# Cross-attention and routed feed-forward on eight cores: x turned raw, W_q centred by a product, and the deviation moved into the exponential

## Chip, cores and metric

The kernel runs on the 8 cores of one Trainium2 chip, each with its own share of the queries, and without any exchange between cores. The metric is the device time of the slowest core in microseconds. The median of 3 runs of the kernel before is 37.39 us (37.31 to 37.43).

## The reference

One layer: cross-attention with 16 heads of 8 on a layer-normed x, then a feed-forward part of 32 routed experts and a shared one. What the change touches is the first half:

```python
x = x + xattn(_layernorm(x), ctx, ctx, mask, w_q, w_k, w_v, w_o, b_o)
# _layernorm: (x - mean) / sqrt(var + 1e-5)
Q, K, V = query @ w_q.T, key @ w_k.T, value @ w_v.T      # split in 16 heads of 8
scores = Q K^T / sqrt(8); scores = where(mask == 0, -1e9, scores)
out = softmax(scores) @ V;  return out @ w_o.T + b_o
x = x + ffn(_layernorm(x), ...)                          # 8 of 32 experts, and a shared one
```

x is 4 x 256 x 128, ctx the same, and all is float32.

## The kernel before

**Tiling.** A core holds 128 queries (one per partition) of one batch element and all 256 keys. The 16 heads go in 8 units of 2 heads (`UNITS`, `UH`); the scores of a unit, 128 queries x 2 x 256 keys, fill one PSUM bank. Four units are computed in one batch, since a product of 8 rows of head dimension takes only a group of 32 rows of the array: `q_placed` holds q with zeros everywhere but in one head's rows of each group, so that four products run beside each other.

**Order.** The instruction streams of the five engines are written by hand (`nc.Block`), each in program order, with semaphores between them. There is no scheduler.

**The start.** SyncE (SP) issues the loads of x, mask, v_in (W_v, W_o and the router's weights), the rows of b_o and the router's bias, and three large weights. ScalarE (ACT) issues k_in, one load with ctx turned, W_k, W_q and `place_rows`. VectorE (DVE) takes mean and variance of x (L534, L535), writes the centred `xc` (L536) and var + eps (L537). GpSimd (POOL) makes `rstd` of it with a power (L245). TensorE (PE) runs 8 filler products (`keep_awake`, L343), the k product (L348), turns `xc` (L351), runs another filler, turns `rstd` broadcast along rows (L354) and makes q from W_q and `xcT` (L356). ScalarE copies `xcT`, `kT` and `rstdT` from PSUM (L478 to L482). VectorE multiplies q by the place mask and `rstdT` into `q_placed`, four times (L542).

**Attention.** For each unit: TensorE adds mask and scores in PSUM (L280, L290); VectorE takes the negated maximum of two heads (L547); ScalarE makes two exponentials, with the maximum as the bias, and sums them by an accumulator, which a second instruction reads out (L489); TensorE turns the probabilities (L305); VectorE copies them to SBUF (L553), ScalarE two of the units (L495); TensorE multiplies by the values (L332). When all sums are there, VectorE takes their reciprocals (`zinv`, L581), spreads them (L582), TensorE turns them (L385), and the output of attention is scaled with that (`oT`, L603).

**GpSimd beside it.** Behind `rstd` it adds up W_o and x + b_o in halves for their means (L249 to L259), and writes both centred (L265, L267), for the second layer norm.

**The rest.** The output projection, the second norm, the router on VectorE, gate, up and down products on TensorE.

## Time and profile before

| what | value |
|---|---|
| median of 3 runs | 37.39 us (37.31 to 37.43) |
| the profiled execution | 37.51 us |
| its span on the slowest core (core 1) | 35.8 us |
| spans of the eight cores | 34.4 to 35.8 us |
| TensorE busy | 31.5 us, 88% |
| VectorE busy | 21.5 us, 60% |
| ScalarE busy | 16.6 us, 46% |
| GpSimd busy | 8.3 us, 23% |
| DMA read | 4.03 MB |

The busy shares are means over stages with different limits. The times of rows below count from the start of the core's own span, and the profiled execution's time stands 1.7 us above the span. In the page's chain of waits TensorE holds 48% of the span, VectorE 28%, and DMA 11%, all of it the load of k_in.

### The profile page before, as it was taken

What the parts mean: (1) busy time and instruction counts of PE and PEld (TensorE: products, weight loads), DVE (VectorE), ACT (ScalarE), POOL (GpSimd) and SP (SyncE); (2) the same over time, 40 slices, a digit from 0 to 9 for tenths busy, and PEclk for the clock granted to TensorE, in tenths of its full rate; (3) what the DMA queues carried; (4) which work ended last, traced back from release to release, by engine and by line L of the source; (5) the groups of instructions that cost most, each with busy time, mean ns of one, the idle gap of its engine ahead of it and who ended that gap; (6) DMA issues with size and microseconds to landing.
All of it is one profiled execution on the core that took longest, in us unless ns stands there. A gap on an engine that the chain in (4) does not pass through costs nothing.

```text
span 35.8 us, 753 instructions; the slowest of 8 cores (34.4 to 35.8 us)
## 1 busy us (share of the span) xinstructions
PE 31.5 (88%) x270; PEld 23.7 (66%) x270; DVE 21.5 (60%) x67; ACT 16.6 (46%) x52; POOL 8.3 (23%) x26
## 2 busy tenths in 40 slices
PE   0999969959999999999999898999999999999400
PEld 1333053445846956987597686999999999989100
DVE  0000091094999999999931152698885899893300
ACT  0690000800399999999930040798316594000000
POOL 3990008000048778400000006000000019200000
PEclk9999999999999999999999999999999999999999
DMA  0028996568998999996541000001000000000010
GB/s 0 1 22 322 259 159 55 57 221 248 266 302 292 311 331 350 282 331 273 234 164 49 0 0 0 0 0 27 0 0 0 0 0 0 0 0 0 0 60 13
DMA packets 1299, 4.14 MB, mean 116 GB/s; under 512 B 144, under 2 KB 784, under 8 KB 912
## 3 DMA queue, kind: packets, MB, share of 16 engines
q1 hardware_dynamic: 1152, 3.83, 37.9%
q10 hardware_dynamic: 144, 0.26, 1.9%
q8 instruction: 2, 0.03, 0.3%
q14 instruction: 1, 0.01, 0.1%
HBM read 4.03 MB, written 0.07 MB: 115 GB/s over the span
## 4 chain that ended last, share of the span: by engine, by line
PE 48%; DVE 28%; DMA 11%; issue 3%; POOL 2%; ACT 1%
DVE minus_top L547 13%; PE o_ps L447 11%; DMA k_in<-in_kpack 11%; PE t_ps L421 9%; DVE probT L553 8%; PE s_ps L429 7%; PE o_ps L332 4%; PE t_ps L348 3%; PE s_ps L290 3%; POOL rstd L271 2%; PE t_ps L399 1%; PE s_ps L421 1%; DVE v_wide L567 1%; PE s_ps L343 1%; DVE q_placed L542 1%
## 5 line engine op out<-in xcount | busy, mean ns | idle before, releaser
L489 ACT ACTIVATE prob<-s_ps,minus_top 128x256 f32<-128x256 f32 x14 | 6.5, 508 | 2.4 <-DVE minus_top L547 2.4
L547 DVE TENSOR_REDUCE minus_top<-s_ps 128x2 f32<-128x512 f32 x7 | 4.4, 683 | 0.5 <-PE s_ps L290 0.5
L343 PE MATMUL s_ps<-const-bfloat16-1.0 128*32 128x512 bf16 x9 | 4.0, 605 | 0.8 <-PEq L723 0.8
L447 PE MATMUL o_ps<-wd_sb,hid 128*128 128x128 f32 x34 | 4.1, 278 | 0.0
L447 PEld LDWEIGHTS o_ps<-wd_sb,hid 128*128 128x128 f32 x34 | 4.0, 192 | 0.1
L429 PE MATMUL s_ps<-x1cT,wu_sb 128*128 128x128 f32 x32 | 4.0, 278 | 0.0
L421 PE MATMUL t_ps<-x2T,wg_sb 128*128 128x128 f32 x30 | 3.8, 275 | 0.0
L429 PEld LDWEIGHTS s_ps<-x1cT,wu_sb 128*128 128x128 f32 x32 | 3.8, 194 | 0.0
L290 PE MATMUL s_ps<-kT,q_placed 32*128 32x256 f32 x28 | 3.4, 399 | 0.4 <-DVE q_placed L542 0.4
L421 PEld LDWEIGHTS t_ps<-x2T,wg_sb 128*128 128x128 f32 x30 | 3.6, 192 | 0.0
L489 ACT ACTIVATION_READ_ACCUMULATOR prob<-s_ps,minus_top 128x1 f32 x14 | 3.4, 241 | 0.0
L520 ACT ACTIVATE gate<-t_ps 128x512 f32<-128x512 f32 (+2 forms) x5 | 2.3, 489 | 2.1 <-PE t_ps L421 2.1
L290 PEld LDWEIGHTS s_ps<-kT,q_placed 32*128 32x128 f32 x28 | 2.1, 184 | 1.6 <-issue 1.5
L343 PEld LDWEIGHTS s_ps<-const-bfloat16-1.0 128*32 128x32 bf16 x9 | 1.1, 131 | 3.0 <-issue 3.0
L619 DVE TENSOR_TENSOR hid<-gw_sb,s_ps 128x512 f32<-128x512 f32 (+1 forms) x5 | 2.8, 579 | 0.3
L534 DVE BATCH_NORM_STATS2 stats<-x_sb 128x6 f32<-128x128 f32 x1 | 0.3, 294 | 4.4 <-DMA x_sb<-in_x 4.4
L275 POOL TENSOR_TENSOR gw_sb<-gate,up_sb 128x512 f32<-128x512 f32 x1 | 1.3, 1272 | 7.1 <-ACT gate L520 7.1
L305 PE MATMUL t_ps<-ident,prob 128*128 128x128 f32 x16 | 2.5, 280 | 0.0
L627 DVE TENSOR_TENSOR gw_sb<-s_ps,gate 128x512 f32<-128x512 f32 (+1 forms) x4 | 2.2, 552 | 0.4 <-ACT gate L520 0.4
L280 PE MATMUL s_ps<-bias,identb 128*128 128x512 bf16 x7 | 2.3, 380 | 0.0
L305 PEld LDWEIGHTS t_ps<-ident,prob 128*128 128x128 f32 x16 | 1.8, 141 | 0.6 <-issue 0.5
L271 POOL TENSOR_TENSOR rstd<-vareps,minus_half 128x1 f32<-128x1 f32 x1 | 0.6, 575 | 7.0 <-DVE vareps L608 7.0
(114 smaller groups left out, 51.2 us busy)
## 6 DMA issues: line engine op xcount, KB each, us to landing
wu_sb<-in_wuT SPq DMA_DIRECT2D x1, 1088.0 KB, 11.4
wg_sb<-in_wgT SPq DMA_DIRECT2D x1, 1088.0 KB, 14.2
wd_sb<-in_wdT SPq DMA_DIRECT2D x1, 1088.0 KB, 16.4
k_in<-in_kpack ACTq DMA_DIRECT2D x1, 258.0 KB, 3.9
v_in<-in_vpack SPq DMA_DIRECT2D x1, 144.0 KB, 4.0
mask_sb<-in_mask SPq DMA_DIRECT2D x1, 128.0 KB, 3.7
row_sb<-in_rows SPq DMA_DIRECT2D x1, 80.0 KB, 8.1
x_sb<-in_x SPq DMA_DIRECT2D x1, 64.0 KB, 3.6
```

The source lines that it names most:

```text
L280: return nc.tensor.matmul(place, identb[:, :], bias[:, :].unsqueeze(1).broadcast_to([P, heads, S]), start=not later, stop=later, skip_grou ...
L290: last = nc.tensor.matmul(s_place(BATCH * b + j, i), q_placed[rows_of, UH * b + i, :], kT[rows_of, :], start=(i == 0 and BATCH * b + j in ...
L305: last = nc.tensor.transpose(t_place(u, i)[:, c, :], prob[:, u, i, c * P:(c + 1) * P], ident)
L343: nc.tensor.matmul(bank[0:ROWS, :], ones[:, 0:ROWS], ones, start=True, stop=True, skip_group_check=True)
L421: last = nc.tensor.matmul(g_place(k)[:, i * P:(i + 1) * P], wg_sb[:, (first + i) * P:(first + i + 1) * P], x2T[:, :], start=True, stop=True)
L429: last = nc.tensor.matmul(u_place(k)[:, i * P:(i + 1) * P], wu_sb[:, (first + i) * P:(first + i + 1) * P], (x1cT if k else x2T)[:, :], sta ...
L447: last = nc.tensor.matmul(o_ps[:, 0:D], hid[:, k, i * P:(i + 1) * P], wd_sb[:, first + i, :], start=(k == 0), stop=(k == NFG - 1 and i == ...
L489: nc.scalar.activation(prob[:, u, i, :], s_place(u, i), ACT.Exp, bias=minus_top[:, h:h + 1], accum_out=z[:, r, slot:slot + 1]).then_inc(p_ ...
L520: nc.scalar.activation(gate[:, k, 0:count * P], g_place(k), ACT.Silu).then_inc(gate_ready, 1)
L547: nc.vector.tensor_reduce(minus_top[:, UH * u:UH * (u + 1)], s_bank(u).rearrange("q (i k) -> q i k", k=S), AX.X, ALU.max, negate=True).the ...
L553: nc.vector.tensor_copy(probT[:, u, :, :].rearrange("k c q -> k (c q)"), t_bank(u)).then_inc(pT_dve, 1)
L619: nc.vector.tensor_tensor(hid[:, k, 0:count * P].rearrange("f (i t) -> f i t", t=P), gw_sb[:, k, 0:count * P].rearrange("f (i t) -> f i t" ...
```

## The change

Five edits:

1. x, k_in, mask and v_in become columns of one tensor in memory, `first`. ScalarE now issues two loads, W_q with `place_rows` first, then ctx and W_k.
2. x is turned as it is. In place of centring x, W_q is centred over the model dimension: a product with all ones gives the column sums, and VectorE writes W_q minus 1/128 of them. One filler fewer ahead (`WARM` 7), and the filler between the turns is gone.
3. `rstd` isn't turned, copied and multiplied into `q_placed` any more; `q_placed` is q times the place mask alone, so the scores lack the factor `rstd`.
4. GpSimd multiplies each unit's two negated maxima by `rstd` into `minus_scaled`.
5. The exponentials take `minus_scaled` as the bias and `rstd` as the scale, and wait for GpSimd's semaphore instead of VectorE's.

TensorE's queue from its start to the first scores. Before, `t_ps` from `ident,xc` is the turn of x, `o_ps` from `ident,rstd` that of the deviation:

```order
L343 MATMUL s_ps<-const-bfloat16-1.0 32x512 x8
L348 MATMUL t_ps<-k_in 128x256
L351 MATMUL t_ps<-ident,xc 128x128
L343 MATMUL s_ps<-const-bfloat16-1.0 32x512
L354 MATMUL o_ps<-ident,rstd 128x128
L356 MATMUL t_ps<-xcT,k_in 128x128
L280 MATMUL s_ps<-bias,identb 128x512
L290 MATMUL s_ps<-kT,q_placed 128x256 x8
```

The same place in the changed kernel:

```order
L362 MATMUL s_ps<-const-bfloat16-1.0 32x512 x7
L368 MATMUL t_ps<-ident,x_sb 128x128
L370 MATMUL o_ps<-k_in,all_ones 128x128
L372 MATMUL t_ps<-k_in 128x256
L375 MATMUL t_ps<-xT,wq_centred 128x128
L299 MATMUL s_ps<-bias,identb 128x512
L309 MATMUL s_ps<-kT,q_placed 128x256 x8
```

The turn of x moved ahead of the k product, the sums of W_q came in between, and a filler and the turn of the deviation left.

GpSimd's queue behind `rstd`, before, where `minus_top` doesn't appear:

```order
L245 TENSOR_TENSOR rstd<-vareps,minus_half 128x1 [waits var_ready,pool_set]
L249 TENSOR_TENSOR halves<-v_in 128x64 [waits loaded_v]
L252 TENSOR_TENSOR xb<-x_sb,row_sb 128x128 [waits loaded_rows,loaded_x]
L254 TENSOR_TENSOR halves<-xb 128x64 [waits xb_ready]
L259 TENSOR_TENSOR halves<-halves 128x2x32 [waits halved]
```

And in the changed kernel, to the same sum of halves:

```order
L247 TENSOR_TENSOR rstd<-vareps,minus_half 128x1 [waits var_ready,pool_set]
L251 TENSOR_SCALAR minus_scaled<-minus_top,rstd 128x2 [waits top_ready,rstd_ready]
L251 TENSOR_SCALAR minus_scaled<-minus_top,rstd 128x2 [waits top_ready] x3
L264 TENSOR_TENSOR halves<-v_in 128x64 [waits loaded_v]
L267 TENSOR_TENSOR xb<-x_sb,row_sb 128x128 [waits loaded_rows,loaded_x]
L251 TENSOR_SCALAR minus_scaled<-minus_top,rstd 128x2 [waits top_ready]
L270 TENSOR_TENSOR halves<-xb 128x64 [waits xb_ready]
L251 TENSOR_SCALAR minus_scaled<-minus_top,rstd 128x2 [waits top_ready]
L256 TENSOR_TENSOR halves<-halves 128x2x32 [waits halved]
```

Four scalings stand ahead of W_o's sum, the fifth and sixth between the sums of x; two more follow further down.

The diff, cut to its core:

```diff
-WARM = 8
+WARM = 7
+X0, K0, MASK0, V0, FIRST = 0, D, D + KPACK, D + KPACK + S, D + KPACK + S + VPACK
...
-            sp.dma_start(x_sb[:, :], x).then_inc(d_x, 16)
-            sp.dma_start(mask_sb[:, :], mask).then_inc(d_mask, 16)
-            sp.dma_start(v_in[:, :], vpack).then_inc(d_v, 16)
+            sp.dma_start(x_sb[:, :], first[:, X0:X0 + D]).then_inc(d_x, 16)
+            sp.dma_start(mask_sb[:, :].bitcast(F32), first[:, MASK0:MASK0 + S]).then_inc(d_mask, 16)
+            sp.dma_start(v_in[:, :], first[:, V0:V0 + VPACK]).then_inc(d_v, 16)
...
+            def scale_top(first, count, tops):
+                pool.wait_ge(top_ready, tops)
+                nc.gpsimd.tensor_scalar(minus_scaled[:, first:first + count], minus_top[:, first:first + count], rstd[:, :], None,
+                                        ALU.mult).then_inc(scaled_ready, 1)
...
             keep_awake(WARM, m_ps)
 
+            pe.wait_ge(ident_set, 2)
+            pe.wait_ge(d_x, 16)
+            nc.tensor.transpose(xT_place, x_sb[:, :], ident).then_inc(xT_ps, 1)
+            pe.wait_ge(d_wq, 16)
+            nc.tensor.matmul(wq_sums_place, all_ones[:, :], wq, start=True, stop=True).then_inc(wq_sums_ps, 1)
             pe.wait_ge(d_k, 16)
             nc.tensor.matmul(k_place, wk, ctxT, start=True, stop=True).then_inc(k_ps, 1)
-            pe.wait_ge(ident_set, 2)
-            pe.wait_ge(xc_ready, 1)
-            nc.tensor.transpose(xcT_place, xc[:, :], ident).then_inc(xcT_ps, 1)
-            keep_awake(1, m_ps)
-            pe.wait_ge(rstd_ready, 1)
-            nc.tensor.transpose(rstdT_place, rstd[:, :].broadcast_to([P, P]), ident).then_inc(rstdT_ps, 1)
-            pe.wait_ge(xcT_ready, 1)
-            nc.tensor.matmul(q_place, wq, xcT[:, :], start=True, stop=True).then_inc(q_ps, 1)
+            pe.wait_ge(wq_centred_ready, 1)
+            pe.wait_ge(xT_ready, 1)
+            nc.tensor.matmul(q_place, wq_centred[:, :], xT[:, :], start=True, stop=True).then_inc(q_ps, 1)
...
-            act.dma_start(k_in[:, :], kpack).then_inc(d_k, 16)
+            act.dma_start(k_in[:, WQ0:KPACK], first[:, K0 + WQ0:K0 + KPACK]).then_inc(d_wq, 16)
+            act.dma_start(k_in[:, 0:WQ0], first[:, K0:K0 + WQ0]).then_inc(d_k, 16)
...
-            act.wait_ge(rstdT_ps, 1)
-            nc.scalar.activation(rstdT[:, :], rstdT_place, ACT.Copy).then_inc(rstdT_ready, 1)
-
             def exponentials(u):
-                act.wait_ge(top_ready, u + 1)
+                act.wait_ge(scaled_ready, u + 1)
...
-                                         ACT.Exp, bias=minus_top[:, h:h + 1],
+                                         ACT.Exp, bias=minus_scaled[:, h:h + 1], scale=rstd[:, :],
...
-            nc.vector.tensor_scalar(xc[:, :], x_sb[:, :], mean_var[:, 0:1], None, ALU.subtract).then_inc(xc_ready, 1)
             nc.vector.tensor_scalar(vareps[:, :], mean_var[:, 1:2], EPS, None, ALU.add).then_inc(var_ready, 1)
+            dve.wait_ge(wq_sums_ps, 1)
+            nc.vector.scalar_tensor_tensor(out=wq_centred[:, :], in0=wq_sums_place, scalar=-1.0 / D, in1=wq,
+                                           op0=ALU.mult, op1=ALU.add).then_inc(wq_centred_ready, 1)
...
-                nc.vector.scalar_tensor_tensor(out=q_placed[:, t, :], in0=q_place, scalar=place_rows[:, t:t + 1], in1=rstdT[:, :],
-                                               op0=ALU.mult, op1=ALU.mult).then_inc(q_placed_ready, 1)
+                nc.vector.tensor_scalar(q_placed[:, t, :], q_place, place_rows[:, t:t + 1], None,
+                                        ALU.mult).then_inc(q_placed_ready, 1)
```

## Rows read from the trace of the kernel before

**Rows 1.** Cores: time from first to last instruction, mean granted TensorE clock.

```profile
core 0: 34.7 us, clock 1.000
...
core 1: 35.8 us, clock 1.000
...
core 5: 35.7 us, clock 1.000
```

**Rows 2.** Timeline (start us, us, operation, count) at L542, cores 1, 5, 0.

```profile
7.16 0.35 DVE L542 SCALAR_TENSOR_TENSOR q_placed<-t_ps,k_in,rstdT 128x128 f32<-128x128 f32 x1 [1.62 <-ACT rstdT L482]
...
7.08 0.35 DVE L542 SCALAR_TENSOR_TENSOR q_placed<-t_ps,k_in,rstdT 128x128 f32<-128x128 f32 x1 [2.09 <-ACT rstdT L482]
...
6.09 1.12 DVE L542 SCALAR_TENSOR_TENSOR q_placed<-t_ps,k_in,rstdT 128x128 f32<-128x128 f32 x4 [1.34 <-ACT rstdT L482]
```

**Rows 3.** Timeline of core 1, 4.4 to 6.7 us.

```profile
4.45 0.29 DVE L534 BATCH_NORM_STATS2 stats<-x_sb 128x6 f32<-128x128 f32 x1 [4.45 <-DMA x_sb<-in_x]
...
4.75 1.22 PE L348 MATMUL t_ps<-k_in 128*128 128x256 f32 x2 [0.35 <-DMA k_in<-in_kpack]
...
5.76 0.42 PE L351 MATMUL t_ps<-ident,xc 128*128 128x128 f32 x1
...
6.64 0.39 PE L356 MATMUL t_ps<-xcT,k_in 128*128 128x128 f32 x2
```

**Rows 4.** Timeline of core 5, TensorE behind the k product.

```profile
5.34 0.42 PE L351 MATMUL t_ps<-ident,xc 128*128 128x128 f32 x1
...
5.69 0.61 PE L343 MATMUL s_ps<-const-bfloat16-1.0 128*32 128x512 bf16 x1
```

**Rows 5.** Timeline of core 1, ScalarE.

```profile
6.22 0.28 ACT L478 ACTIVATE xcT<-t_ps 128x128 f32<-128x128 f32 x1 [3.50 <-PE t_ps L351]
6.39 0.38 ACT L480 ACTIVATE kT<-t_ps 128x256 f32<-128x256 f32 x1
...
9.52 0.47 ACT L489 ACTIVATE prob<-s_ps,minus_top 128x256 f32<-128x256 f32 x1 [2.39 <-DVE minus_top L547]
9.89 0.19 ACT L489 ACTIVATION_READ_ACCUMULATOR prob<-s_ps,minus_top 128x1 f32 x1
...
22.58 0.29 ACT L513 ACTIVATE eneg<-t_ps,minus_rstd 128x32 f32<-128x32 f32 x1 [1.04 <-DVE minus_rstd L610]
```

**Rows 6.** Core 1, end of attention: timeline, and one piece of the chain.

```profile
16.27 0.56 ACT L489 ACTIVATE prob<-s_ps,minus_top 128x256 f32<-128x256 f32 x1
16.63 0.29 ACT L489 ACTIVATION_READ_ACCUMULATOR prob<-s_ps,minus_top 128x1 f32 x1
...
16.44 0.68 DVE L553 COPY probT<-t_ps 128x512 f32<-128x512 f32 x1
17.04 0.24 DVE L581 RECIPROCAL zinv<-z 128x16 f32<-128x16 f32 x1
...
14.06 1.27 DVE minus_top L547 x2
```

**Rows 7.** Core 1: a group of the page, then the timeline of VectorE and GpSimd.

```profile
L547 DVE TENSOR_REDUCE minus_top<-s_ps 128x2 f32<-128x512 f32 x7 | 4.4, 683 | 0.5 <-PE s_ps L290 0.5
...
8.79 1.29 DVE L547 TENSOR_REDUCE minus_top<-s_ps 128x2 f32<-128x512 f32 x2 [0.51 <-PE s_ps L290]
...
11.19 0.48 DVE L567 COPY v_wide<-t_ps 128x128 f32<-128x128 f32 x2
...
21.48 0.15 DVE L608 TENSOR_SCALAR vareps<-mean_var 128x1 f32<-128x1 f32 x1
...
10.37 0.45 POOL L252 TENSOR_TENSOR xb<-x_sb,row_sb 128x128 f32<-128x128 f32 x1 [4.03 <-DMA row_sb<-in_rows]
...
13.18 0.25 POOL L263 TENSOR_SCALAR means<-halves 128x2 f32<-128x2 f32 x1
...
21.72 0.57 POOL L271 TENSOR_TENSOR rstd<-vareps,minus_half 128x1 f32<-128x1 f32 x1 [7.01 <-DVE vareps L608]
```

**Rows 8.** DMA issues of the page: KB each, us from issue to landing.

```profile
mask_sb<-in_mask SPq DMA_DIRECT2D x1, 128.0 KB, 3.7
```

More of the change, by code:

```diff
@@ L57, with build @@
 WV0, WO0, GW0, VPACK = 0, P, 2 * P, 2 * P + E
+X0, K0, MASK0, V0, FIRST = 0, D, D + KPACK, D + KPACK + S, D + KPACK + S + VPACK
 def head_at(u, i):
     return GH * (u % BATCH) + UH * (u // BATCH) + i
-def build(nc, x, kpack, vpack, rows, mask, wgT, wuT, wdT, out):
+def build(nc, first, rows, wgT, wuT, wdT, out):
     with ExitStack() as ctx:
@@ L98, in build @@
         rstd = sb("rstd", [P, 1])
-        xc, xcT, xb = sb("xc", [P, D]), sb("xcT", [P, P]), sb("xb", [P, D])
+        xT, xb = sb("xT", [P, P]), sb("xb", [P, D])
         all_ones, ident_sb = sb("all_ones", [P, P]), sb("ident", [P, P])
-        rstdT = sb("rstdT", [P, P])
+        wq_centred = sb("wq_centred", [P, P])
         ident = ident_sb[:, :]
@@ L105, in build @@
         v_wide = sb("v_wide", [P, KC, NGRP * (P + DK)])
-        minus_top = sb("minus_top", [P, H])
+        minus_top, minus_scaled = sb("minus_top", [P, H]), sb("minus_scaled", [P, H])
         prob = sb("prob", [P, UNITS, UH, S])
@@ L245, in _, with add_halves @@
             nc.gpsimd.tensor_tensor(rstd[:, :], vareps[:, :], minus_half[:, :], ALU.pow).then_inc(rstd_ready, 1)
+            def scale_top(first, count, tops):
+                pool.wait_ge(top_ready, tops)
+                nc.gpsimd.tensor_scalar(minus_scaled[:, first:first + count], minus_top[:, first:first + count], rstd[:, :], None,
+                                        ALU.mult).then_inc(scaled_ready, 1)
+            def add_halves(half, steps):
+                pool.wait_ge(halved, steps)
+                nc.gpsimd.tensor_tensor(halves[:, :, 0:half], halves[:, :, 0:half], halves[:, :, half:2 * half],
+                                        ALU.add).then_inc(halved, 1)
+            pool.wait_ge(rstd_ready, 1)
+            for u in range(4):
+                scale_top(UH * u, UH, u + 1)
             half = D // 2
@@ L252, in _ @@
             nc.gpsimd.tensor_tensor(xb[:, :], x_sb[:, :], bo_rows, ALU.add).then_inc(xb_ready, 1)
+            scale_top(UH * 4, UH, 5)
             pool.wait_ge(xb_ready, 1)
             nc.gpsimd.tensor_tensor(halves[:, 0, :], xb[:, 0:half], xb[:, half:D], ALU.add).then_inc(halved, 1)
-            steps = 2
-            while half > 1:
-                half //= 2
-                pool.wait_ge(halved, steps)
-                nc.gpsimd.tensor_tensor(halves[:, :, 0:half], halves[:, :, 0:half], halves[:, :, half:2 * half],
-                                        ALU.add).then_inc(halved, 1)
-                steps += 1
+            scale_top(UH * 5, UH, 6)
+            add_halves(32, 2)
+            add_halves(16, 3)
+            scale_top(UH * 6, UH, 7)
+            add_halves(8, 4)
+            add_halves(4, 5)
+            scale_top(UH * 7, UH, 8)
+            add_halves(2, 6)
+            add_halves(1, 7)
+            steps = 8
             pool.wait_ge(halved, steps)
@@ L472, in _ @@
         def _(act):
[L474 removed]
+            act.dma_start(k_in[:, WQ0:KPACK], first[:, K0 + WQ0:K0 + KPACK]).then_inc(d_wq, 16)
+            act.dma_start(k_in[:, 0:WQ0], first[:, K0:K0 + WQ0]).then_inc(d_k, 16)
             nc.scalar.activation(tiny[:, :], ones[:, 0:1], ACT.Exp)
[L477 to L478 removed]
+            act.wait_ge(xT_ps, 1)
+            nc.scalar.activation(xT[:, :], xT_place, ACT.Copy).then_inc(xT_ready, 1)
             act.wait_ge(k_ps, 1)
             nc.scalar.activation(kT[:, :], k_place, ACT.Copy).then_inc(kT_ready, 1)
[L481 to L482 removed]
             def exponentials(u):
[L485 removed]
+                act.wait_ge(scaled_ready, u + 1)
                 for i in range(UH):
@@ L705 @@
     places = QSCALE * (place_of_row[:, None] == np.arange(GH)[None, :]).astype(np.float32)
+    vpack = np.concatenate([values, out_rows, a["L0_ffn_gate_w"].T], 1)
     shared = {
-        "vpack": np.concatenate([values, out_rows, a["L0_ffn_gate_w"].T], 1),
         "rows": np.concatenate([a["L0_xattn_b_o"], a["L0_ffn_gate_bias"]]),
@@ L716 @@
         q = slice(part * P, (part + 1) * P)
-        arrays = {
-            "x": a["x"][b, q],
-            "kpack": np.concatenate([a["ctx_1024"][b].T, a["L0_xattn_w_k"].T, a["L0_xattn_w_q"].T, places], 1),
-            "mask": a["mask_BxSxS2_ik0"][b, q],
-        } | shared
+        kpack = np.concatenate([a["ctx_1024"][b].T, a["L0_xattn_w_k"].T, a["L0_xattn_w_q"].T, places], 1)
+        mask_words = np.ascontiguousarray(a["mask_BxSxS2_ik0"][b, q]).view(np.float32)
+        arrays = {"first": np.concatenate([a["x"][b, q], kpack, mask_words, vpack], 1)} | shared
         maps.append({f"in_{k}": np.ascontiguousarray(v) for k, v in arrays.items()})
     nc = bacc.Bacc("TRN2", target_bir_lowering=False, num_devices=1)
-    names = ("x", "kpack", "vpack", "rows", "mask", "wgT", "wuT", "wdT")
+    names = ("first", "rows", "wgT", "wuT", "wdT")
     args = [nc.dram_tensor(f"in_{n}", maps[0][f"in_{n}"].shape, mybir.dt.from_np(maps[0][f"in_{n}"].dtype),
```

14 lines of the change are left out of this document (6 added, 8 removed).

## The prediction

> **What bounds the kernel now.** I read the list of cores first, then the timeline of the first 7 us on several cores, the chain of waits, and last the two ends of ScalarE's row of exponentials. The metric is the slowest core, so the first question is why cores that run the same program end at different times. Core 1 starts its first q_placed at 7.16 us and ends at 35.8; core 5 at 7.08 and 35.7; core 0 at 6.09 and 34.7 [rows 1, 2]. The remainder is 28.6 us on each. So the kernel is two parts in series: a start that differs by core and ends at q_placed, and 28.6 us that do not differ. I price the start on core 1, and the rest once.
>
> The start differs by two things: when x and k_in land, and the rate of TensorE. The granted clock reads 1.00 on all cores, yet the rows show both levels: on core 1 the turn of xc at 5.76, one pass of 128 columns, takes 0.42 us (1.2 GHz), the q product at 6.64, two passes of 128, only 0.39 (2.4 GHz) [rows 3]. Its clock rose in between, at about 6.2. Nothing hides this: k_in lands about 4.71, the k product, the turn of xc, the filler, the turned rstd, q and the copy of rstdT follow in line, and q_placed starts 7.16.
>
> In the second part VectorE is nearly full from its first maximum at 8.79 on. ScalarE is full too from 9.52: its 16 exponentials, each with an accumulator read behind it, start 0.45 us apart ((16.27 - 9.52)/15). Its last read ends at 16.92 us, and zinv, which needs it, starts at 17.04, when VectorE's copy of 16.44 makes room [rows 5 to 7]. **ScalarE is thus only about 0.10 us from being the bound.** From zinv on, everything that ends the kernel hangs on it: zinv_wide, the turned sums, 48 products of values, oT, the second half.
>
> **The change, part by part.** The sum is made against the profiled execution, 37.51 us (span 35.8, 1.7 around it); it stands 0.12 above the median of 37.39.
>
> *The new start.* xc, the filler, rstd's turn and its copy leave the line; x's turn and a product of all_ones with W_q enter ahead of the k product. On core 1, x is there at 4.45: turn to 4.87 (0.42, slow level). The next TensorE instruction starts 0.35 behind a slow turn (5.34 to 5.69 on core 5) [rows 4]: the sums of W_q start at 4.80. A slow 128-column fp32 product isn't shown; the slow 256-column one is 1.22, in two passes, and half the columns save 0.21 in each (128 / 1.2 GHz), so 0.79, bounded by 0.39 (the quick q product [rows 3]) and 1.22. I take 0.79: sums done 5.59. VectorE's centring from PSUM takes the 0.35 of today's q_placed form [rows 2]: wq_centred at 5.97. Start to start it is 1.01 for k today (4.75 to 5.76), less 0.43 here: TensorE goes on with k at 5.38 and is free for q at 6.39, so the centring hides behind k. q takes 0.39 to 0.79, with the clock up from 6.2 some 0.4: q_placed at 6.8 instead of 7.16, **-0.36 us**. xT's copy (0.28) ends near 5.2, hidden. On a core where x lands half a microsecond sooner the same steps end near 6.5, so core 1 stays last. Bounds: -0.1 (loads later by 0.3) to -0.8 (q quick, landings as on the better cores).
>
> *The loads.* k and ctx are now ScalarE's second issue, at about 1.2 where SP issues the mask today; the mask lands 3.7 us behind its issue, at 4.9 [rows 8], and k's piece is half as large again, so 4.9 to 5.2, against 4.71. It would be late by up to 0.5, but k's product can't start before 5.38 on core 1: nothing there. W_q's 66 KB go where x's 64 KB go. The issue costs ScalarE 0.4 us at a time when only the table load waits. Strided rows of one tensor instead of whole tensors: no row shows it; I take 0, with up to 0.3 later in the range, 0.1 earlier.
>
> *q_placed as one scalar product* instead of two multiplications: VectorE's starts are 0.26 apart today ((1.12 - 0.34) / 3), plain copies of the same size 0.20 (0.48 for two less 0.28) [rows 2, 7], so the scores, which wait for the first two, start up to 0.06 sooner: **-0.06**, from 0 to -0.1.
>
> *GpSimd between maximum and exponential.* Today ScalarE starts 0.04 behind a maximum (8.79 + 0.69 = 9.48, exponential at 9.52). Now VectorE to GpSimd costs 0.09 (21.48 + 0.15 to 21.72), a two-column scalar product 0.25 (the row of means), and the way on, taken like VectorE's to ScalarE, 0.04 [rows 7]: 0.38 less 0.04, and some 0.01 for a first look at rstd's semaphore. Only the first of eight is on the path, since afterwards ScalarE is behind: **+0.35**, from 0.25 (GpSimd's times are rough) to 0.6. Queued behind the waits on GpSimd are wo's and xb's sums and the centred copies, which TensorE wants only when all 64 products of values are done: a delay of 2 us is hidden there. The fifth scaling stands behind xb, which waits for row_sb (10.37) [rows 7]; unit 4's exponentials start at 9.52 + 8 x 0.45 = 13.1 today, so that is hidden too.
>
> *rstd as the exponential's scale.* This adds no instruction, but a second per-partition operand to all 16. What one costs, two pairs of rows show. A 256-column copy without any takes 0.38 us, the exponential with minus_top as bias 0.47: +0.09. The 32-column exponential with only a scale operand takes 0.29; without one, carried down from 128 columns (0.28) and 256 (0.38), it would be 0.205: +0.085 [rows 5]. What both together cost, no row shows: 0 if they are read at once, 0.09 if one after the other. The copy to kT starts 0.11 before the copy to xcT ends (6.39 against 6.50), and an exponential's read 0.10 before the exponential's end (9.89 against 9.99), operand or not, so a longer duration shows in full. I take 0.088 each, as each operand alone costs: 16 x 0.088 = **+1.41**.
>
> The Trainium skill says so outright: in "ScalarE: Activation LUTs", section "What ACT_TABLE_LOAD costs", an ACTIVATE has a fixed part with immediates and "each `[128,1]` pointer operand adds ≈ 93 ns". By that figure the term would be an estimated 1.49. The single-operand rows here agree; that two of them add is shown by no row.
>
> *What hides it.* Only the 0.10 at zinv. The last maximum is there at 15.33 [rows 6], the exponentials of the last unit start at 9.52 + 14 x 0.45 = 15.82 today and 1.6 later then, so ScalarE never waits for VectorE again. Turns of units 4 to 7 come late on TensorE; the copies of VectorE wait in turn, but zinv is last.
>
> **Sum:** -0.36 - 0.06 + 0.35 + 1.41 - 0.10 = +1.24; 37.51 + 1.24 = 38.75, and from the median 38.63. I say **38.6 us**. Its own range, from the bounds above, is 38.1 to 39.1.
>
> **The rivals.**
> A. *The two operands are read together.* Then ScalarE's pitch stays 0.45 and the sum is -0.36 - 0.06 + 0.35 - 0.10 = -0.17: 37.2 us, faster by 0.5%. For it: the sequence of read and exponential might have room. Against it: each operand alone lengthens its instruction, and starts follow ends.
> B. *Half of the second read is hidden* (0.045 each): 16 x 0.045 = 0.7 in place of 1.41, 37.9 us.
> C. *Slower still: TensorE's clock rises later.* With one filler fewer TensorE falls idle 0.43 us sooner (512 / 1.2 GHz) and waits for x (4.45 on core 1), and the later filler is gone. On core 1 the clock rose at about 6.2, after TensorE had worked since its first filler with one pause of 0.35 us, and on core 5 not before 5.7 [rows 3, 4]. If it stays low through the first scores, q costs 0.4 more, and if half of the 1.63 us from q_placed to the first maximum (7.16 to 8.79 [rows 2, 7]) is streaming that doubles, 0.8 more: 38.63 + 1.2 = 39.8 us. It decides once the pause on the slowest core is too long. Against it: core 1 had a pause already and its clock rose. The skill's "TensorE: Matmul & The Clock Gate", section "Part 4: PE-mode transpose", adds that a transpose does not count as a busy TensorE; no run here shows that, and x's turn is one of the things put into the gap.
>
> **How the numbers follow.** Forecast 0.67, A 0.20, B 0.06, C 0.07. About 0.3% (0.11 us) is what a measurement of this kernel can tell from no change. The forecast, B and C are slower. A, whose front gain may be 0.1 to 0.8, splits into 0.15 faster, 0.04 same, 0.01 slower. I give faster 0.16, same 0.05, slower 0.79. The range is 37.2 to 39.1: it holds the forecast, B and the upper half of A.
>
> **What would show it.** The pitch of the exponentials: 0.54 means the operands add, 0.45 rival A. A gap between ScalarE's last accumulator read and zinv of about 0.02 means that ScalarE now sets zinv; then VectorE and TensorE must show idle time before it. The first exponential should start 0.4 behind the first maximum; q_placed at 6.3 to 6.9 on the slow cores. The remainder from q_placed to the end should be 28.6 + 1.6 = 30.2 us on every core. I am wrong if that remainder is below 29.5, or if q_placed is later than 7.2.

## The result, and the profile after

The changed kernel takes 40.84 us (median of 4 runs, 40.56 to 41.17), the kernel before 37.41 beside it: a ratio of 1.088, interval 1.082 to 1.094. I had said 38.6, at most 39.1. The direction was right, the size was not: +3.4 us instead of +1.2. Where the executions of one kernel fall into a faster and a slower group, as those of the kernel before do beside the later runs, the ratios compare the faster ones. The profiled execution took 40.77 us. Its cores, by the list of spans and mean granted clock:

```profile
core 0: 38.9 us, clock 1.000
core 1: 38.4 us, clock 1.000
core 2: 39.1 us, clock 1.000
core 3: 38.3 us, clock 1.000
core 4: 38.0 us, clock 0.954
core 5: 36.3 us, clock 1.000
core 6: 38.0 us, clock 0.955
core 7: 38.3 us, clock 0.952
```

One core, 5, is only 0.5 us beyond the slowest of before (35.8 in [rows 1]); the other seven end 1.7 to 2.8 us later than core 5. That spread is the first thing to read: what costs every core the same can't make it. The timeline of core 2, the slowest (start us, us, engine, line, operation, output <- inputs; in brackets the idle time before and what ended it):

```profile
1.21 0.46 ACTq L494 DMA_DIRECT2D k_in<-in_first  x1
...
3.40 0.29 DVE L551 BATCH_NORM_STATS2 stats<-x_sb 128x6 f32<-128x128 f32 x1 [3.40 <-DMA x_sb<-in_first]
...
3.90 0.47 PE L368 MATMUL t_ps<-ident,x_sb 128*128 128x128 f32 x1
...
4.17 0.63 PE L370 MATMUL o_ps<-k_in,all_ones 128*128 128x128 f32 x2
...
6.17 1.22 PE L372 MATMUL t_ps<-k_in 128*128 128x256 f32 x2 [1.37 <-DMA k_in<-in_first]
...
7.86 1.13 DVE L561 TENSOR_SCALAR q_placed<-t_ps,k_in 128x128 f32<-128x128 f32 x4 [1.61 <-PE t_ps L375]
...
8.36 1.85 PE L309 MATMUL s_ps<-kT,q_placed 32*128 32x256 f32 x16
...
10.22 1.89 DVE L566 TENSOR_REDUCE minus_top<-s_ps 128x2 f32<-128x512 f32 x3 [1.24 <-PE s_ps L309]
...
11.10 0.31 POOL L251 TENSOR_SCALAR minus_scaled<-minus_top,rstd 128x2 f32<-128x2 f32 x1 [6.28 <-DVE minus_top L566]
...
11.44 0.56 ACT L506 ACTIVATE prob<-s_ps,minus_scaled,rstd 128x256 f32<-128x256 f32 x1 [3.62 <-POOL minus_scaled L251]
...
20.02 0.27 ACT L506 ACTIVATION_READ_ACCUMULATOR prob<-s_ps,minus_scaled,rstd 128x1 f32 x1
...
20.32 0.25 DVE L599 RECIPROCAL zinv<-z 128x16 f32<-128x16 f32 x1 [1.00 <-ACT prob L506]
```

x is there at 3.40, sooner than before (4.45 on core 1 [rows 3]), and the sums of W_q are done at 4.80. Then TensorE stands idle 1.37 us, until the context and W_k land: 4.9 us behind the issue at 1.21. The same rows on core 5, where they landed soonest, and on core 7:

```profile
4.86 0.70 PE L372 MATMUL t_ps<-k_in 128*128 128x256 f32 x2
...
5.82 1.13 DVE L561 TENSOR_SCALAR q_placed<-t_ps,k_in 128x128 f32<-128x128 f32 x4 [0.48 <-PE t_ps L375]
...
6.31 1.15 PE L309 MATMUL s_ps<-kT,q_placed 32*128 32x256 f32 x16 [0.32 <-DVE q_placed L561]
...
7.45 1.89 DVE L566 TENSOR_REDUCE minus_top<-s_ps 128x2 f32<-128x512 f32 x3 [0.51 <-PE s_ps L309]
...
8.66 0.56 ACT L506 ACTIVATE prob<-s_ps,minus_scaled,rstd 128x256 f32<-128x256 f32 x1 [2.69 <-POOL minus_scaled L251]
...
5.87 0.70 PE L372 MATMUL t_ps<-k_in 128*128 128x256 f32 x2 [1.42 <-DMA k_in<-in_first]
...
7.33 2.09 PE L309 MATMUL s_ps<-kT,q_placed 32*128 32x256 f32 x16 [0.32 <-DVE q_placed L561]
```

Here the two levels of the clock are to be seen. The first 16 score products take 1.15 us on core 5, as on every core before, and 1.59 to 2.09 on the seven others. There are two kinds among the seven. On cores 0 to 3 the k product takes 1.22, as above on core 2: the clock had not risen yet, and rises only during the scores or behind them. On cores 4, 6 and 7 the k product is quick (0.70), yet the scores, on core 7 from 7.33 on, are slow: the clock was up and fell again. The column of granted clocks tells only the second kind: it reads 0.952 to 0.955 on cores 4, 6 and 7, and 1.000 on cores 0 to 3.

Between marks of the timeline, the slowest core of before against the slowest of now (starts; the brackets of the last column use core 5's durations, and those of the kernel before on core 0, as those at 2.4 GHz). On core 0 before, the k product started at 4.30 and q_placed at 6.09 [rows 2], 1.79 us, where core 1 needed 2.41, because core 1's clock was low there:

```profile
4.30 0.70 PE L348 MATMUL t_ps<-k_in 128*128 128x256 f32 x2 [0.24 <-DVE xc L536]
```

The stretches:

| stretch | before, core 1 | after, core 2 | difference |
|---|---|---|---|
| start of the k product | 4.75 | 6.17 | +1.42, the landing |
| k product to q_placed | 2.41 | 1.69 | -0.72 (-0.83 for the shorter line; the low clock cost 0.62 before and costs 0.73 now) |
| q_placed to first maximum | 1.63 | 2.36 | +0.73, the clock (scores 1.85 for 1.15) |
| first maximum to first exponential | 0.73 | 1.22 | +0.49, GpSimd |
| first exponential to zinv | 7.52 | 8.88 | +1.36, the exponentials |
| zinv to the end | 18.76 | 18.78 | 0 |

Sum +3.3: landing 1.4, clock 0.85, exponentials 1.35, GpSimd 0.5, less 0.8 for the shorter line. Against a changed kernel at full rate the low clock costs core 2 1.46 us, but the kernel before paid 0.62 of such a cost too. The page's DMA issues for core 2 (KB, us from issue to landing) show the landing again; its second row is the mask, which took 3.7 before [rows 8]:

```profile
k_in<-in_first ACTq DMA_DIRECT2D x1, 192.0 KB, 4.9
...
mask_sb<-in_first SPq DMA_DIRECT2D x1, 128.0 KB, 4.7
...
k_in<-in_first ACTq DMA_DIRECT2D x1, 66.0 KB, 2.8
x_sb<-in_first SPq DMA_DIRECT2D x1, 64.0 KB, 2.6
```

On this core the first load of each queue lands sooner than anything did on core 1 before, the second a microsecond later than its like. Over the eight cores the piece with the context and W_k takes 3.6 to 4.9 us from its issue and lands at 4.8 to 6.1; the single load of before took 3.2 to 3.9 and landed at 4.0 to 4.7. The mask is later on five cores (4.2 to 4.7) and sooner on three (2.7 to 3.0).

### The profile page after: what moved, and what is told of

It is laid out like the page before. It is cut to its first block, busy times and chain, and to the rows that moved or that the text cites. A ratio compares the mean times of both kernels' runs of the same rounds, so it can differ in the third digit from the quotient of the medians.

```text
span 39.1 us, 760 instructions; the slowest of 8 cores (36.3 to 39.1 us)
## 1 busy us (share of the span) xinstructions
PE 33.3 (85%) x269; PEld 24.6 (63%) x269; DVE 21.9 (56%) x67; ACT 17.9 (46%) x51; POOL 10.3 (26%) x34
## 4 chain that ended last, share of the span: by engine, by line
PE 46%; ACT 23%; DMA 13%; DVE 6%; issue 2%; POOL 2%; ACTq 1%; POOLq 0%
ACT prob L506 23%; DMA k_in<-in_first 13%; PE o_ps L466 10%; PE t_ps L440 9%; PE s_ps L448 7%; PE s_ps L309 5%; PE o_ps L351 4%; PE t_ps L372 3%; DVE minus_top L566 2%; POOL rstd L290 1%; PE t_ps L418 1%; PE s_ps L440 1%; PE t_ps L375 1%; PE s_ps L299 1%; ACTq L493 1%
## 5 line engine op out<-in xcount | busy, mean ns | idle before, releaser
L506 ACT ACTIVATE prob<-s_ps,minus_scaled,rstd 128x256 f32<-128x256 f32 x14 | 7.7, 586 | 3.6 <-POOL minus_scaled L251 3.6
L251 POOL TENSOR_SCALAR minus_scaled<-minus_top,rstd 128x2 f32<-128x2 f32 x8 | 2.3, 290 | 8.2 <-DVE minus_top L566 8.2
L309 PE MATMUL s_ps<-kT,q_placed 32*128 32x256 f32 x28 | 4.1, 517 | 0.1
L362 PE MATMUL s_ps<-const-bfloat16-1.0 128*32 128x512 bf16 x7 | 3.1, 624 | 0.8 <-PEq L739 0.8
L309 PEld LDWEIGHTS s_ps<-kT,q_placed 32*128 32x128 f32 x28 | 2.7, 261 | 1.7 <-ACT kT L500 0.8
L324 PE MATMUL s_ps<-ident,prob 128*128 128x128 f32 x16 | 2.7, 286 | 0.7 <-ACT prob L506 0.4
L506 ACT ACTIVATION_READ_ACCUMULATOR prob<-s_ps,minus_scaled,rstd 128x1 f32 x14 | 3.2, 227 | 0.0
L324 PEld LDWEIGHTS s_ps<-ident,prob 128*128 128x128 f32 x16 | 1.7, 140 | 1.8 <-ACT prob L506 1.0
```

The lines of the kernel that those rows point to most:

```text
L251: nc.gpsimd.tensor_scalar(minus_scaled[:, first:first + count], minus_top[:, first:first + count], rstd[:, :], None, ALU.mult).then_inc(sc ...
L309: last = nc.tensor.matmul(s_place(BATCH * b + j, i), q_placed[rows_of, UH * b + i, :], kT[rows_of, :], start=(i == 0 and BATCH * b + j in ...
L324: last = nc.tensor.transpose(t_place(u, i)[:, c, :], prob[:, u, i, c * P:(c + 1) * P], ident)
L362: nc.tensor.matmul(bank[0:ROWS, :], ones[:, 0:ROWS], ones, start=True, stop=True, skip_group_check=True)
L506: nc.scalar.activation(prob[:, u, i, :], s_place(u, i), ACT.Exp, bias=minus_scaled[:, h:h + 1], scale=rstd[:, :], accum_out=z[:, r, slot:s ...
```

## The experiments

Theory L: the split load is what went wrong; it lands late, and the pause that it leaves costs the clock. Theory T: the attention terms (exponential, GpSimd) are larger than I said. A further rival was the layout, that is the strided rows of one tensor. Ratios are against the kernel before on the same chip.

**The second operand alone.** The kernel before, with a column of ones as the scale of its exponentials.

```
-   ACT.Exp, bias=minus_top[:, h:h + 1],
+   ACT.Exp, bias=minus_top[:, h:h + 1], scale=all_ones[:, 0:1],
...
+   act.wait_ge(ones_set, 1)
    for u in range(UNITS):
```

> The kernel before, and its 16 exponentials take a column of ones as a per-partition scale besides the maximum as bias; nothing else changes, the output stays the same. Theory: the second operand costs 0.09 us in each, so the starts lie 0.54 us apart instead of 0.45, the row of exponentials is 1.45 us longer, VectorE's copy hides 0.10 of it: about 38.8 us. Rival (the operand is free beside the first, and the 0.54 of the changed kernel comes from the way of the maxima over GpSimd): 37.4 us and 0.45 apart.

Measured 39.02 us, ratio 1.041 (1.034 to 1.049). The pitch of the exponentials went from 0.450 to 0.543 us, the same as in the changed kernel. The timeline of core 1 at the end of the exponentials:

```profile
16.92 0.28 ACT L489 ACTIVATION_READ_ACCUMULATOR prob<-s_ps,minus_top,all_ones 128x1 f32 x1
...
17.24 0.25 DVE L582 RECIPROCAL zinv<-z 128x16 f32<-128x16 f32 x1 [1.01 <-ACT prob L489]
```

VectorE now idles 1.01 us and starts zinv 0.04 behind ScalarE's last read; before it was VectorE's own copy that held zinv back [rows 6]. The remainder from q_placed to the end is 30.0 to 30.1, +1.46. Operands add: rivals A and B are out. A small part of the 1.46 is not the operand's length: from the first maximum to the first exponential it is 0.79 instead of 0.73, and only this first one has a second semaphore to wait for, that of the ones.

**The hop through GpSimd alone.** The kernel before, its maxima multiplied by ones on GpSimd in the changed kernel's order.

```
+   nc.gpsimd.tensor_scalar(minus_scaled[...], minus_top[...], all_ones[:, 0:1], None, ALU.mult)
-   act.wait_ge(top_ready, u + 1)
+   act.wait_ge(scaled_ready, u + 1)
```

> The kernel before, with each unit's two maxima multiplied by one on GpSimd ahead of the exponentials, in the order of the changed kernel; the exponentials keep one operand. Theory: only the first hop is on the path, 0.53 us where it was 0.04, less 0.10 of slack at zinv: +0.4, 37.8 us, with the exponentials 0.45 apart. Rival (GpSimd holds ScalarE back at every unit): gaps between units and more than 38.5 us.

Measured 37.9 us, ratio 1.011 (1.002 to 1.020), remainder 29.02 (+0.41), pitch unchanged at 0.450. Timeline of core 1:

```profile
7.99 1.89 DVE L564 TENSOR_REDUCE minus_top<-s_ps 128x2 f32<-128x512 f32 x3 [0.51 <-PE s_ps L307]
...
8.78 0.31 POOL L250 TENSOR_SCALAR minus_scaled<-minus_top,all_ones 128x2 f32<-128x2 f32 x1 [3.15 <-DVE minus_top L564]
...
9.12 0.48 ACT L506 ACTIVATE prob<-s_ps,minus_scaled 128x256 f32<-128x256 f32 x1 [2.81 <-POOL minus_scaled L250]
```

From the first maximum to the first exponential it is 1.13 instead of 0.73. The 1.1% is small, but the rows show the hop. With both attention terms known, 1.46 and 0.41 to 0.49, theory T explains 0.2 us (1.87 in the remainder of core 5 for my 1.66); most of the 2.2 us between forecast and result lies ahead of q_placed and in the scores.

**Fillers in the pause.** The changed kernel with four fillers (512 columns each) between the sums of W_q and the k product.

```
    nc.tensor.matmul(wq_sums_place, all_ones[:, :], wq, start=True, stop=True).then_inc(wq_sums_ps, 1)
+   keep_awake(4, m_ps)
    pe.wait_ge(d_k, 16)
```

> The changed kernel with four filler products between the sums of W_q and the k product, where TensorE waits for k_in. Theory: the low clock in the first scores comes from this idle stretch, so the 16 score products take 1.15 us on all cores instead of 1.6 to 2.1; the fillers themselves delay k's product by up to 0.4 where k_in lands early. Net about -0.7: 40.1 us. Rival (the clock follows something else, the power of the chip or the loads): scores still 2 us, 40.8 to 41.2 us.

Measured 39.75 us, ratio 1.063 (1.054 to 1.072). Timeline of core 6:

```profile
4.74 1.50 PE L362 MATMUL s_ps<-const-bfloat16-1.0 128*32 128x512 bf16 x4
6.17 0.70 PE L373 MATMUL t_ps<-k_in 128*128 128x256 f32 x2
```

On all eight cores the k product takes 0.70 and the first scores 1.15: with the pause filled, no core is at the low level. The landing of the second piece is late as before, at 4.4 to 6.1 us. On core 6 it is 4.5 behind the issue:

```profile
k_in<-in_first ACTq DMA_DIRECT2D x1, 192.0 KB, 4.5
```

That is at 5.7, and the k product starts at 6.17: on seven of eight cores it stands directly behind the fillers, on core 0 by 1.7 us after its operands have landed. So the fillers give 1.1 us back though they hold the k product up; the clock behind the pause costs the median 1.1 us or more.

**Own tensors, split kept.** x, mask and values from tensors of their own, k_in still in two pieces.

```
-   sp.dma_start(x_sb[:, :], first[:, X0:X0 + D])
+   sp.dma_start(x_sb[:, :], x)
...
-   act.dma_start(k_in[:, 0:WQ0], first[:, K0:K0 + WQ0])
+   act.dma_start(k_in[:, 0:WQ0], kpack[:, 0:WQ0])
```

> The changed kernel with its loads taken from separate tensors as before, instead of column ranges of one; the split of k_in into two loads stays. Theory (the late landing of ctx and W_k comes from their being a second, later issue): they still land 3.6 to 4.9 us behind their issue, 40.8 us. Rival (strided rows of one tensor are slower to read): they land by 5.0 us on every core, q_placed starts 0.5 to 1 us sooner and the time is 39.9 us or less.

Measured 40.72 us, ratio 1.087 (1.077 to 1.097), as the changed kernel. The second piece lands 4.7 us behind its issue on the slowest core, and 3.8 to 4.7 on all. The layout is not the cause.

**One load, layout kept.** k_in in one piece from the joint tensor.

```
-   act.dma_start(k_in[:, WQ0:KPACK], first[:, K0 + WQ0:K0 + KPACK]).then_inc(d_wq, 16)
-   act.dma_start(k_in[:, 0:WQ0], first[:, K0:K0 + WQ0]).then_inc(d_k, 16)
+   act.dma_start(k_in[:, :], first[:, K0:K0 + KPACK]).then_inc(d_k, 16)
```

> The changed kernel with k_in loaded in one piece again, from the shared tensor. Theory (ctx and W_k land late because they are ScalarE's second issue): they land by 4.8 us on all cores as before the change, q_placed starts at 6.0 to 7.0 and the low clock in the scores is rare, so about 39.4 us. Rival (the total of bytes decides, or raw x's turn pushes it): k's product still starts 5.2 to 6.2, 40.7 us.

Measured 38.6 us, ratio 1.028 (1.025 to 1.032): 2.2 us of the 3.4 are gone. (The ratio is against seven of 15 executions of the kernel before, those of 37.4 to 37.7; more on them with the run of one filler fewer.) Timeline of core 6, the last here:

```profile
4.42 0.80 PE L370 MATMUL o_ps<-k_in,all_ones 128*128 128x128 f32 x2
5.01 1.06 PE L372 MATMUL t_ps<-k_in 128*128 128x256 f32 x2
...
6.84 1.15 PE L309 MATMUL s_ps<-kT,q_placed 32*128 32x256 f32 x16 [0.32 <-DVE q_placed L560]
```

k follows the sums without a wait, q_placed starts at 5.3 to 6.3 on the eight cores, scores take 1.15 on all of them, the remainder is 30.4 to 30.6. I had expected 39.4. That the time equals my forecast of 38.6 is partly luck: q_placed comes 0.5 sooner than the 6.8 of my sum, and the remainder is 0.3 longer than its 30.2.

**The old attention on the new start.** Split load kept; rstd back into q_placed, no second operand, no GpSimd (the core of the edit).

```
-   ACT.Exp, bias=minus_scaled[:, h:h + 1], scale=rstd[:, :],
+   ACT.Exp, bias=minus_top[:, h:h + 1],
```

> The changed kernel's start and loads with the attention of the kernel before: rstd turned and multiplied into q_placed, maxima straight to ScalarE, one operand in the exponentials. Theory: the rest from q_placed to the end is 28.6 us again on cores with quick scores and 29.5 on cores with slow ones, so 1.85 less than the changed kernel: 39.0 us, still slower than before by the late loads and the clock. Rival (the start is a gain and only the attention lost): 37.1 us.

Measured 40.06 us, ratio 1.071 (1.066 to 1.076), a microsecond above what I expected; six executions took 39.08 to 40.61, so the ratio tells little. The profiled execution was the fastest, 39.08, with scores at 1.2 GHz on three cores and remainders of 28.6, or 29.2 to 29.6 on those three. The changed kernel has 30.5, and 31.0 to 31.4: the old attention gives its 1.8 to 1.9 us back on every core of this trace. The median falls by only 0.8. The longer executions have no trace, so this stays open; a possible reason comes with the next run.

**One filler fewer in the kernel before**, nothing else.

```
-WARM = 8
+WARM = 7
```

> The kernel before with 7 fillers at the start instead of 8. Theory: the clock falls by the long wait for k_in, not by one filler, and here the wait is 0.4 us longer at most: 37.4 to 37.7 us, scores 1.15 us on nearly all cores. Rival (one filler fewer is enough to lose the clock): scores of 2 us on some cores and 38.3 us.

Measured 40.34 us, ratio 1.072 (1.064 to 1.080). I had thought one filler harmless; against the faster executions of the kernel before, 37.4 to 37.7, it costs 2.8 us. But that kernel is near the edge itself. Beside the first runs it took 37.1 to 37.6 each time; of its 15 executions beside this run seven took 37.4 to 37.7 and eight 38.3 to 40.4, and in each of the eight one to three cores ended at 36.6 to 38.7 where the others ended at 34.5 to 35.9. Beside the later runs it was seven of 15. These executions have no trace, so that their scores ran at 1.2 GHz is likely, not shown. With 7 fillers all four executions took 39.95 to 40.45: the filler makes late cores rarer, not impossible. The timeline of core 2 with 7:

```profile
4.76 1.22 PE L348 MATMUL t_ps<-k_in 128*128 128x256 f32 x2 [0.79 <-DMA k_in<-in_kpack]
...
6.94 0.63 PE L356 MATMUL t_ps<-xcT,k_in 128*128 128x128 f32 x2
...
8.19 2.09 PE L290 MATMUL s_ps<-kT,q_placed 32*128 32x256 f32 x16 [0.19 <-DVE q_placed L542]
```

Against [rows 3] the pause ahead of k is 0.79 instead of 0.35 us; q takes 0.63 instead of 0.39 and the scores 2.09. Five cores of eight ran their k product and their scores at 1.2 GHz; the three that had risen by the k product (0.70) kept full rate behind pauses of 0.79 to 0.93. On three of the five the clock stayed low beyond the scores, and ScalarE waited for VectorE's later maxima (0.27, 0.17 and 0.31 us on core 2), which it never did in the trace of before: pitch 0.50 to 0.53, remainder up to 30.8. With the second operand the pitch is 0.543 anyway and hides this. It may be what the longer executions with the old attention suffered; in its profiled execution the pitch was 0.45 on every core.

**The filler back in the changed kernel.** The same edit reversed, WARM = 8.

> The changed kernel with 8 fillers at the start again, all else as changed. Theory (one filler fewer loses the clock, as it did in the kernel before): the score products take 1.15 us on nearly all cores and the time is 40.0 us. Rival (with the split load TensorE waits so long for ctx and W_k that the clock is lost with 8 fillers too): still 2 us on several cores, 40.8 us.

Measured 40.77 us (39.16 to 41.1, four executions). With the load split the filler doesn't save the clock in three of them: in the profile, of the execution of 41.1, four cores show scores of 1.73 to 2.09. The spans of the fourth, 36.6 to 37.4 in 39.16 us, would fit full rate on every core, but it has no trace. The median is the changed kernel's, 40.84.

**The other piece first.** Context and W_k loaded first and multiplied first, W_q second.

```
+   act.dma_start(k_in[:, 0:WQ0], first[:, K0:K0 + WQ0]).then_inc(d_k, 16)
    act.dma_start(k_in[:, WQ0:KPACK], first[:, K0 + WQ0:K0 + KPACK]).then_inc(d_wq, 16)
-   act.dma_start(k_in[:, 0:WQ0], first[:, K0:K0 + WQ0]).then_inc(d_k, 16)
```

> The changed kernel with ScalarE's two loads in the other order, ctx and W_k first, and TensorE's k product ahead of the sums of W_q. Theory (whichever load is issued second lands late): k's product starts by 4.5 us, W_q lands 4.8 to 5.5, and q_placed starts 6.3 to 7.0: 39.9 us. Rival (the larger piece is late wherever it stands): k's product again starts at 5.2 or later.

Measured 40.62 us, ratio 1.085 (1.079 to 1.091). Now k starts at 4.2 to 4.3 on every core and the 66 KB of W_q are late: 4.3 us behind their issue on the slowest core, where they took 2.8 as the first, and 3.2 to 4.3 on the eight, where they took 2.4 to 3.0. Whichever piece goes second is late. The time is not the 39.9 us that I expected, because five cores still ran their scores in 1.95 to 2.09. Three of these, 1, 2 and 5, had no pause ahead of q longer than the 0.38 us for VectorE's centring. Core 2, and then core 4, which did the same at the same times and rose:

```profile
6.04 0.80 PE L375 MATMUL t_ps<-xT,wq_centred 128*128 128x128 f32 x2 [0.38 <-DVE wq_centred L555]
...
7.37 2.09 PE L309 MATMUL s_ps<-kT,q_placed 32*128 32x256 f32 x16
...
6.04 0.49 PE L375 MATMUL t_ps<-xT,wq_centred 128*128 128x128 f32 x2 [0.38 <-DVE wq_centred L555]
...
7.07 1.15 PE L309 MATMUL s_ps<-kT,q_placed 32*128 32x256 f32 x16 [0.32 <-DVE q_placed L561]
```

**Why the second is late.** Three kernels of which only the landing is read, not the time. In the first the other queue issues nothing behind x until k_in has landed; in the second the same with k_in in one piece; in the third the second loads change queues.

```
+   sp.wait_ge(d_k, 16)
    sp.dma_start(mask_sb[:, :].bitcast(F32), first[:, MASK0:MASK0 + S]).then_inc(d_mask, 16)
```

> The changed kernel, except that the other queue issues nothing behind x until the piece with the context and W_k has landed: no mask, values, rows or FFN weights share the DMA engines with it. In the changed kernel this piece lands 4.9 us behind its issue at 1.2, a first load 2.8. Theory S (it is late since SP's transfers share the DMA engines): it lands 2.8 to 3.3 behind its issue, so the k product starts at 4.1 to 4.5 behind the sums of W_q. Theory Q (it is late since it is the second load of its queue, whatever the others do): still 4.4 to 5.2 behind its issue, k product at 5.4 to 6.2. By both the mask lands 3 us later than now, and the bias and scores with it, so the total (40 to 42 us) says nothing; the landing is what is read.

> The control to the run above: k_in in one piece of 258 KB, and again nothing but x beside it. With company the one piece landed 3.6 us behind its issue. Theory S (shared DMA engines): 2.8 to 3.2, at 3.6 to 4.0. Theory Q (place in its own queue): 3.4 to 3.6 as before, since it was never second. Total again moved by the late mask, 39 to 41 us.

> The changed kernel with the second loads of the two queues exchanged: the context and W_k behind x on SP's queue, the mask behind W_q on ScalarE's. Both theories leave k's piece late by 4.4 to 5.2 us behind its issue at 1.2 (S: the company is the same; Q: it is second again), total 40 to 41 us. A landing of 3.7 or less would mean that ScalarE's queue is the slower one, which neither says.

They took 42.43, 40.03 and 40.9 us, in two, two and one executions. The landing of k_in among the DMA issues of a page (KB, us), first for the single load with its company, from the run above:

```profile
k_in<-in_first ACTq DMA_DIRECT2D x1, 258.0 KB, 3.6
```

The split load without company:

```profile
k_in<-in_first ACTq DMA_DIRECT2D x1, 192.0 KB, 3.8
```

The single load without company:

```profile
k_in<-in_first ACTq DMA_DIRECT2D x1, 258.0 KB, 3.1
```

The split load with the queues exchanged:

```profile
k_in<-in_first SPq DMA_DIRECT2D x1, 192.0 KB, 4.8
```

Each theory had half. On the slowest cores, which these pages show, the second piece without company lands 3.8 behind its issue instead of 4.9: 1.1 us is the other queue's mask, values, rows and weights. The single load loses only 0.5 to the same company (3.6 against 3.1). But alone, too, the two pieces are complete at 5.0 (1.2 + 3.8) and the one piece with the same bytes at 3.9 (0.8 + 3.1): 1.1 us is the split itself, of which 0.4 is the later issue. Exchanging the queues changes nothing (4.8). The medians over the eight cores say the same in smaller steps: the second piece lands at 5.7 with company and 4.8 without, the one piece at 4.1 and 3.8. It isn't so on each core: without company the split load was complete on cores 1 and 4 at 3.7 and 3.6, as soon as the single one.

By the page the two pieces are 288 packets with 3.2% of 16 engines' 39.1 us, the one piece in the kernel before 144 packets with 1.9% of 35.8. The number of packets doesn't explain that. In the kernel with fillers the 288 packets took 2.3% of 37.7 us, on a core where the second piece landed 3.2 behind its issue, and a single load of 144 packets from the joint tensor took 2.4% of 36.9. What the remaining 0.7 us of the split are stays open.

**The part of the change that pays.** Raw x, centred W_q and the joint tensor, but one load and the old attention, in three versions. The first has 8 fillers ahead and the one behind x's turn, the second 7 and the third 8 without that one. The first against the third:

```
     pe.wait_ge(d_x, 16)
     nc.tensor.transpose(xT_place, x_sb[:, :], ident)
+    keep_awake(1, m_ps)
     pe.wait_ge(d_k, 16)
     nc.tensor.matmul(wq_sums_place, all_ones[:, :], wq, start=True, stop=True)
```

> Raw x turned and W_q centred by the product, but k_in in one load, 8 fillers and one more behind x's turn, and the attention of the kernel before. Theory: behind k_in's landing the turn of xc and a filler (0.40 to 0.78 us) give way to the sums of W_q (0.23 to 0.58): 0.2 us sooner, 37.2 us. Rival (the sums and VectorE's centring lie on the path): 37.6 us.

> Raw x turned, W_q centred by the product, k_in in one load, 7 fillers, and the attention of the kernel before. Theory: the run with one load took 38.6 us, the attention is worth 1.85, so 36.8 us with the clock held. Rival (with rstd's turn back in TensorE's line the start is no shorter than before, or the clock is lost again on some cores): 37.4 us or above.

> The same as c_v3 with 8 fillers. Theory: the fillers end at about 4.24 us, before k_in lands on most cores, so the time is the same within 0.1 and the clock is safer: 36.9 us. Rival (the eighth filler delays x's turn and the sums of W_q where the loads land early): 37.1 us.

With a filler behind the turn: 37.72 us, ratio 1.004 (1.000 to 1.009), no gain; the filler and the sums stand in line ahead of k, which starts at 4.9 to 6.0. Without it and with 7 fillers: 37.08 us (36.93 to 38.27), ratio 0.989 (0.985 to 0.994). With 8: 37.2 (37.03 to 37.31), 0.992 (0.989 to 0.995). The timeline of core 6, the slowest with 7:

```profile
4.21 0.45 PE L353 MATMUL t_ps<-ident,x_sb 128*128 128x128 f32 x1 [0.24 <-DMA x_sb<-in_first]
...
4.99 1.06 PE L357 MATMUL t_ps<-k_in 128*128 128x256 f32 x2
...
6.67 1.13 DVE L549 SCALAR_TENSOR_TENSOR q_placed<-t_ps,k_in,rstdT 128x128 f32<-128x128 f32 x4 [0.95 <-ACT rstdT L488]
...
7.17 1.15 PE L294 MATMUL s_ps<-kT,q_placed 32*128 32x256 f32 x16 [0.41 <-DVE q_placed L549]
```

q_placed at 6.67 instead of 7.16, and scores at full rate on all cores of the three traces: x's turn and the sums of W_q stand where the pause was. I had expected 36.8 and 36.9; q_placed starts 0.3 later than with one load and the new attention (6.34), for here the turn and the copy of rstd are in the line again, as the wait in the third row shows. These two versions beat both kernels; against the one before it is 0.8 to 1.1%. They are also steadier: with 8 fillers all eight executions took 37.03 to 37.31, while seven of the 15 of the kernel before beside them took 38.85 to 40.4. With 7 fillers one of six took 38.27, one core ending at 36.5, so the eighth filler is the safer choice.

## Why the prediction was wrong, step by step

*The loads: the step that failed.* I took k's piece to land at 4.9 to 5.2, by the mask's 3.7 us [rows 8], and held it hidden behind the sums of W_q until 5.38. It landed at 4.8 to 6.1, the k product started at 4.9 to 6.2, and the landing was hidden on core 5 alone. The mask's row was the landing of one load among four; the change put 192 KB at the same place, and the mask itself went from 3.7 to 4.7 on the slowest core. I priced the moved load and not what the split does to everything issued beside it. Landing and lost clock together are worth 2.2 us by the single-load run, about all that was missing.

*The clock: a rival with the wrong chance.* Rival C named the mechanism (one filler fewer, a pause, a clock that rises later, scores at 1.2 GHz), which is what cores 0 to 3 show, the slowest core among them, and a price of 1.2 us; filling the pause gave 1.1. I gave it 0.07, and the argument against it, that core 1 had a pause and its clock rose, is what failed: that pause was 0.35 us in one execution, and with a single filler fewer the kernel before took 40.3 in place of 37.5. One quiet case at 0.35 said nothing of 1 us, nor of the next execution. The two errors were also one, as the late landing made the pause; but with the other piece first three cores were slow without it. Priced together they would have stood at 39.8 plus the landing.

*What I weighed from the Trainium skill there* ("TensorE: Matmul & The Clock Gate", section "Part 4: PE-mode transpose", that a transpose does not count as busy in the same way) stays open: with one load x's turn stands in the gap and the clock held on all eight cores, but the sums of W_q stand there too.

*The new start: right in kind.* With one load q_placed starts at 6.3 at the latest, 6.67 with the old attention, where I had 6.8 for 7.16. The sums took 0.63 to 0.80 on cores with a slow clock, for my 0.79. One step of the sum was short: from q's start I allowed 0.4 to q_placed, where [rows 2, 3] have 0.52 (6.64 to 7.16), so that it should have read 6.9 and -0.25. The last versions gain 0.3 to 0.4 us.

*q_placed in one multiplication: nothing.* I took -0.06. The first maximum stands 1.63 behind q_placed (7.45 less 5.82), exactly as before (8.79 less 7.16); the four still take 1.13.

*GpSimd's hop: a little small.* 0.35 forecast; 0.49 measured in the changed kernel, 0.40 alone. By the chain of waits VectorE's first maximum ends at 10.92, GpSimd starts at 11.10: 0.18 where I had 0.09 from one other pair of rows, and 0.31 for the scaling where I had 0.25. The second scaling starts 0.10 behind its maximum, so the 0.18 is the first one's; it alone waits for a second semaphore, rstd's, for which I had 0.01. With one semaphore, in the run with the hop alone, the first took 0.10 too. Behind the first unit nothing, as said.

*The second operand: right.* 1.41 forecast; 0.093 for each of 16, so 1.49, and +1.46 in the remainder of the run with it alone, the slack and the first wait included. This is also the figure in the Trainium skill, "ScalarE: Activation LUTs", section "What ACT_TABLE_LOAD costs" (93 ns for each pointer operand); the runs now show that it holds for the second as for the first.

*The slack at zinv: right.* 1.36 more between first exponential and zinv for 1.49 of longer exponentials: 0.13 were hidden, for my 0.10.

*The remainder as a test.* I had said 30.2 on every core, and that q_placed later than 7.2 would refute me. The remainder is 30.48 on core 5 and 30.95 to 31.44 elsewhere; q_placed came at 7.86. Both parts of the kernel were longer, the second by the clock, which I had treated as a matter of the first.

## What to carry to other kernels

Splitting a load so that its first piece comes sooner moved the second piece later on every core, and the mask, issued beside it, on five of eight; price the last piece on the path, on the slowest core, and not the first. Where TensorE waits for a load, ask what its clock does in that wait: a term that makes an arrival late and a rival about the clock are one case and need one price. A per-partition operand on ScalarE costs its 0.09 us in every instruction, so folding a factor into 16 exponentials is dearer than one multiplication ahead of them.
